# Row statistics of a sandwich layer: inverse roots as a power on GpSimd in place of Newton steps on VectorE

## The edit

The Newton sequence leaves VectorE, with the integer start value, the two steps, the mask product and the bias product. VectorE now stops at the variance plus epsilon in column 14 (the factor 256 that the Newton form carried is gone) and signals one of four new semaphores. GpSimd raises that column to the power -0.5 with a tensor-tensor operation against a column of -0.5, multiplies by the mask where there is one, forms the bias, and signals the semaphore that ScalarE already waited for. GpSimd's queue, which held only the residual adds and the loads of weights, now holds the roots too, in the order in which VectorE makes the statistics. The K and V loads stay ahead of all of them.

```diff
+            pool.memset(half, -0.5).then_inc(s_half, 1)
             for j in range(8):
                 pool.dma_start(out=K_sb[:, j * 4096:(j + 1) * 4096],
...
+            def root(st, done, mask=None):
+                nonlocal roots
+                r, b = st[:, 20:21], st[:, 21:22]
+                pool.tensor_tensor(out=r, in0=st[:, 14:15], in1=half, op=ALU.pow
+                                   ).then_inc(s_root, 1)
+                roots += 1
+                pool.wait_ge(s_root, roots)
+                if mask is not None:
+                    pool.tensor_tensor(out=r, in0=r, in1=mask, op=ALU.mult).then_inc(s_root, 1)
+                    roots += 1
+                    pool.wait_ge(s_root, roots)
+                pool.tensor_scalar(out=b, in0=st[:, 12:13], scalar1=r, scalar2=-1.0,
+                                   op0=ALU.mult, op1=ALU.mult).then_inc(done, 1)
...
+            def out_root(u):
+                pool.wait_ge(s_vy, u + 1)
+                root(sto[u % 2], s_yst)
...
+                for w in range(NT[c]):
+                    if w >= 1:
+                        attn_root(c, w - 1)
+                    for i in ln1_during(c, w):
+                        ln1_root(c + 1, i)
+                    if w >= 1:
+                        residual(BASE[c] + w - 1)
+                        ln2_root(c, w - 1)
...
             for u in range(32):
+                out_root(u)
                 pool.wait_ge(s_x1b[u % 4], 16 * (u // 4 + 1))
                 pool.wait_ge(s_z, u + 1)
                 pool.tensor_tensor(out=x1b[u % 4], in0=x1b[u % 4], in1=zb[u % 2], op=ALU.add
                                    ).then_inc(s_out, 1)
...
-            def scale_bias(st, sem_done, mask=None):
...
-                stepped(dve.tensor_scalar(out=sh.bitcast(I32), in0=v.bitcast(I32), scalar1=1,
-                                          scalar2=None, op0=ALU.logical_shift_right))
-                stepped(dve.tensor_scalar(out=y0.bitcast(I32), in0=sh.bitcast(I32),
-                                          scalar1=-1.0, scalar2=float(MAGIC),
-                                          op0=ALU.mult, op1=ALU.add))
-                stepped(dve.scalar_tensor_tensor(out=a, in0=y0, scalar=v, in1=y0,
-                                                 op0=ALU.mult, op1=ALU.mult))
-                stepped(dve.scalar_tensor_tensor(out=y1, in0=a, scalar=-3.0, in1=y0,
-                                                 op0=ALU.add, op1=ALU.mult))
-                stepped(dve.scalar_tensor_tensor(out=a2, in0=y1, scalar=v, in1=y1,
-                                                 op0=ALU.mult, op1=ALU.mult))
-                stepped(dve.scalar_tensor_tensor(out=r, in0=a2, scalar=-12.0, in1=y1,
-                                                 op0=ALU.add, op1=ALU.mult))
-                if mask is not None:
-                    stepped(dve.tensor_tensor(out=r, in0=r, in1=mask, op=ALU.mult))
-                dve.scalar_tensor_tensor(out=b, in0=st[:, 12:13], scalar=-1.0, in1=r,
-                                         op0=ALU.mult, op1=ALU.mult).then_inc(sem_done, 1)
...
                 moments(st, zb[u % 2])
-                stepped(dve.tensor_scalar(out=st[:, 14:15], in0=st[:, 13:14],
-                                          scalar1=4 * EPS, scalar2=256.0,
-                                          op0=ALU.add, op1=ALU.mult))
-                scale_bias(st, s_yst)
+                dve.tensor_scalar(out=st[:, 14:15], in0=st[:, 13:14], scalar1=4 * EPS,
+                                  scalar2=None, op0=ALU.add).then_inc(s_vy, 1)
```

More of the change, by code:

```diff
@@ L100, in build_program @@
         s_step = sem("dve_step")
+        s_v1, s_vp, s_v2, s_vy = (sem("ln1_var"), sem("attn_var"), sem("ln2_var"),
+                                  sem("out_var"))
+        s_half, s_root = sem("minus_half"), sem("pool_step")
         s_ln1, s_post, s_ln2 = sem("ln1_scale"), sem("attn_scale"), sem("ln2_scale")
@@ L119, in build_program @@
         sto = [sb(ctx, f"sto_{i}", [128, 24], F32) for i in range(2)]
+        half = sb(ctx, "half", [128, 1], F32)
         l2e = sb(ctx, "l2e", [128, 4], F32)
@@ L312, in residual @@
                                    ).then_inc(s_x1, 1)
[L314 to L322, removed]
+            roots = 0
@@ new lines, in ln1_root, with attn_root, ln2_root @@
+            def ln1_root(c, i):
+                n = BASE[c] + i
+                pool.wait_ge(s_v1, n + 1)
+                root(st1[n % 2], s_ln1)
+            def attn_root(c, t):
+                n = BASE[c] + t
+                pool.wait_ge(s_vp, n + 1)
+                root(stp[n % 2], s_post)
+            def ln2_root(c, t):
+                n = BASE[c] + t
+                pool.wait_ge(s_v2, n + 1)
+                if t >= TILES[c]:
+                    pool.wait_ge(s_msk, 16)
+                root(st2[n % 2], s_ln2, msk_sb[:, 0:1] if t >= TILES[c] else None)
@@ new lines, in out_root, with load_weights @@
+            def out_root(u):
+                pool.wait_ge(s_vy, u + 1)
+                root(sto[u % 2], s_yst)
+            def load_weights():
+                pool.wait_ge(p_s, NSB * NCH)
+                for name, dram, dst in (("k", wkT, Wk_sb), ("r", wrT, Wr_sb), ("v", wvT, Wv_sb)):
+                    for h in range(2):
+                        pool.dma_start(out=dst[:, h * 4096:(h + 1) * 4096],
+                                       in_=dram[h * 128:(h + 1) * 128, :]).then_inc(s_w[name][h], 16)
@@ new lines, in pool_program @@
+            pool.wait_ge(s_half, 1)
+            for i in range(NT[0]):
+                ln1_root(0, i)
+            for c in range(NCH):
+                if c > 0:
+                    attn_root(c - 1, NT[c - 1] - 1)
+                    residual(BASE[c] - 1)
+                    ln2_root(c - 1, NT[c - 1] - 1)
+                if c == NCH - 1:
+                    load_weights()
+                for w in range(NT[c]):
[6 more added lines that the diff above has]
+                        ln2_root(c, w - 1)
@@ L323, in pool_program @@
+            attn_root(NCH - 1, NT[-1] - 1)
+            residual(NTALL - 1)
+            ln2_root(NCH - 1, NT[-1] - 1)
             for u in range(32):
+                out_root(u)
                 pool.wait_ge(s_x1b[u % 4], 16 * (u // 4 + 1))
@@ L560, in stepped @@
                 dve.wait_ge(s_step, step)
-            def scale_bias(st, sem_done, mask=None):
-                v, sh, y0 = st[:, 14:15], st[:, 15:16], st[:, 16:17]
-                a, y1, a2 = st[:, 17:18], st[:, 18:19], st[:, 19:20]
-                r, b = st[:, 20:21], st[:, 21:22]
-                stepped(dve.tensor_scalar(out=sh.bitcast(I32), in0=v.bitcast(I32), scalar1=1,
-                                          scalar2=None, op0=ALU.logical_shift_right))
-                stepped(dve.tensor_scalar(out=y0.bitcast(I32), in0=sh.bitcast(I32),
-                                          scalar1=-1.0, scalar2=float(MAGIC),
-                                          op0=ALU.mult, op1=ALU.add))
-                stepped(dve.scalar_tensor_tensor(out=a, in0=y0, scalar=v, in1=y0,
-                                                 op0=ALU.mult, op1=ALU.mult))
-                stepped(dve.scalar_tensor_tensor(out=y1, in0=a, scalar=-3.0, in1=y0,
-                                                 op0=ALU.add, op1=ALU.mult))
-                stepped(dve.scalar_tensor_tensor(out=a2, in0=y1, scalar=v, in1=y1,
-                                                 op0=ALU.mult, op1=ALU.mult))
-                stepped(dve.scalar_tensor_tensor(out=r, in0=a2, scalar=-12.0, in1=y1,
-                                                 op0=ALU.add, op1=ALU.mult))
-                if mask is not None:
-                    stepped(dve.tensor_tensor(out=r, in0=r, in1=mask, op=ALU.mult))
-                dve.scalar_tensor_tensor(out=b, in0=st[:, 12:13], scalar=-1.0, in1=r,
-                                         op0=ALU.mult, op1=ALU.mult).then_inc(sem_done, 1)
             def moments(st, src):
@@ L597, in ln1_stats @@
                 moments(st, xa[n % 2])
-                stepped(dve.tensor_scalar(out=st[:, 14:15], in0=st[:, 13:14], scalar1=EPS,
-                                          scalar2=256.0, op0=ALU.add, op1=ALU.mult))
-                scale_bias(st, s_ln1)
+                dve.tensor_scalar(out=st[:, 14:15], in0=st[:, 13:14], scalar1=EPS,
+                                  scalar2=None, op0=ALU.add).then_inc(s_v1, 1)
             def attn_stats(c, t):
@@ L608, in attn_stats @@
                 moments(st, ps_o[n % 2])
-                stepped(dve.tensor_scalar(out=st[:, 14:15], in0=st[:, 13:14], scalar1=256.0,
-                                          scalar2=l2e[:, t:t + 1], op0=ALU.mult, op1=ALU.add))
-                scale_bias(st, s_post)
+                dve.tensor_scalar(out=st[:, 14:15], in0=st[:, 13:14], scalar1=l2e[:, t:t + 1],
+                                  scalar2=None, op0=ALU.add).then_inc(s_vp, 1)
             def ln2_stats(c, t):
@@ L619, in ln2_stats @@
```

(7 more changed lines are left out.)

## What the kernel has to compute

```python
def _layernorm(x, axis=-1, eps=1e-5):
    m = jnp.mean(x, axis=axis, keepdims=True)
    v = jnp.var(x, axis=axis, keepdims=True)
    return (x - m) / jnp.sqrt(v + eps)
...
def _L0_attn_ref(inputs, key_param_tokens, value_param_tokens):
    scores = jnp.einsum('bld,sd->bls', inputs, key_param_tokens)   # D = 1024, S = 4096
    g = jax.nn.gelu(scores, approximate=False)
    l2 = jnp.linalg.norm(g, axis=-1, keepdims=True)
    w = g / l2 * jnp.sqrt(jnp.asarray(g.shape[-1], g.dtype))
    return jnp.einsum('bls,sv->blv', w, value_param_tokens)
...
    xr = mu_r * x + (1.0 - mu_r) * x_prev
    xk = mu_k * x + (1.0 - mu_k) * x_prev
    r = jax.nn.sigmoid(jnp.einsum('btc,dc->btd', xr, W_r))
    k = jnp.einsum('btc,dc->btd', xk, W_k)
    k_act = jnp.square(jax.nn.relu(k))
    out = r * jnp.einsum('btc,dc->btd', k_act, W_v)
...
x = x + _layernorm(_L0_attn_ref(_layernorm(x, axis=-1), key_tokens, value_tokens), axis=-1)
x = x + _layernorm(_L0_ffn_ref(_layernorm(x, axis=-1), W_r, W_k, W_v, mu_r, mu_k), axis=-1)
```

## Baseline

| what | before |
|---|---|
| time, median (lowest) | 1305.54 us (1305.53) |
| profiled execution: its time / its span | 1304.13 us / 1303.1 us |
| spans of the 8 cores | 1300.1 to 1303.1 us |
| TensorE busy | 1241.9 us, 95% of the span |
| VectorE busy | 925.6 us, 71% |
| ScalarE busy | 423.7 us, 33% |
| GpSimd busy | 170.8 us, 13% |
| chain that ended last | TensorE 93%, VectorE 3%, DMA 2% |

### One profiled run, no edit

How to read it: one execution, slowest core, us unless ns; L and a number is a source line. 1 busy time by engine, 2 the same in 40 slices (tenths; PEclk the granted TensorE clock), 3 DMA queues, 4 the chain that set the end, 5 groups by cost and what they waited for, 6 DMA issues and landing times.

```text
span 1303.1 us, 20168 instructions; the slowest of 8 cores (1300.1 to 1303.1 us)
## 1 busy us (share of the span) xinstructions
PE 1241.9 (95%) x6050; PEld 588.4 (45%) x6050; DVE 925.6 (71%) x2230; ACT 423.7 (33%) x584; POOL 170.8 (13%) x94
## 2 busy tenths in 40 slices
PE   0699999999999999999999999999998999999996
PEld 0244455454554554444444444444443444444442
DVE  2476587488686886976787687587758777877745
ACT  1332242142332423322422332242143344434442
POOL 2000100100101001002001100100112222322222
PEclk9999999999999999999999999999999999999998
DMA  9998321321403314113204403323964544344231
GB/s 174 198 178 145 107 97 34 106 81 33 144 19 87 109 37 127 56 50 113 97 1 127 124 10 85 101 75 53 192 174 133 124 123 147 115 130 124 89 130 65
DMA packets 95451, 133.99 MB, mean 103 GB/s; under 512 B 67552, under 2 KB 67552, under 8 KB 92528
## 3 DMA queue, kind: packets, MB, share of 16 engines
q1 hardware_dynamic: 92176, 109.64, 27.9%
q0 software_dynamic: 3168, 23.07, 10.7%
HBM read 97.53 MB, written 42.21 MB: 107 GB/s over the span
## 4 chain that ended last, share of the span: by engine, by line
PE 93%; DVE 3%; DMA 2%; issue 1%; ACT 0%; POOL 0%; another core or an unknown queue 0%; DVEq 0%; ACTq 0%; POOLq 0%; SPq 0%
PE ps_o L401 35%; PE ps_s L357 34%; PE ps_k L417 8%; PE ps_v L447 8%; PE ps_r L432 8%; DMA xa<-xin 2%; DVE xrT L689 1%; DVE zb L699 0%; DVE sto L587 0%; DVE sto L588 0%; POOL x1b L326 0%; DVE st L587 0%; DVE st L588 0%; ACT ln1T L468 0%
## 5 line engine op out<-in xcount | busy, mean ns | idle before, releaser
L401 PE MATMUL ps_o<-V_sb,gT 128*128 128x512 bf16 x2112 | 460.4, 380 | 2.4 <-DMA V_sb<-vv 2.4
L357 PE MATMUL ps_s<-ln1T,K_sb 128*128 128x512 bf16 (+2 forms) x2304 | 446.5, 357 | 1.4 <-ACT ln1T L468 1.4
L357 PEld LDWEIGHTS ps_s<-ln1T,K_sb 128*128 128x128 bf16 x2304 | 225.9, 98 | 220.9 <-issue 4.4
L401 PEld LDWEIGHTS ps_o<-V_sb,gT 128*128 128x128 bf16 x2112 | 206.3, 98 | 250.4 <-issue 4.6
L501 ACT ACTIVATE gT<-ps_s 128x512 bf16<-128x512 f32 (+2 forms) x288 | 158.1, 549 | 272.8 <-PE ps_s L357 272.6
L636 DVE TENSOR_TENSOR tmp<-gT 128x512 f32<-128x512 bf16 (+2 forms) x279 | 188.1, 676 | 54.1 <-ACT gT L501 34.5
L311 POOL TENSOR_TENSOR yb<-yb,xr 128x1024 f32<-128x1024 f32 x33 | 78.9, 2392 | 828.3 <-ACT yb L479 828.3
L644 DVE TENSOR_TENSOR acc<-acc,tmp 128x512 f32<-128x512 f32 (+2 forms) x279 | 177.1, 635 | 0.9
L417 PE MATMUL ps_k<-xkT,Wk_sb 128*128 128x512 bf16 x512 | 113.7, 383 | 3.7 <-ACT rl L528 3.7
L447 PE MATMUL ps_v<-Wv_sb,kaT 128*128 128x512 bf16 x512 | 115.7, 379 | 0.0
L432 PE MATMUL ps_r<-Wr_sb,xrT 128*128 128x512 bf16 x512 | 115.7, 379 | 0.0
(11 more groups left out here) (68 smaller groups left out, 623.8 us busy)
## 6 DMA issues: line engine op xcount, KB each, us to landing
xa<-xin SPq DMA_DIRECT2D x32, 512.0 KB, 5.3
xr<-xin SPq DMA_DIRECT2D x32, 512.0 KB, 4.3
x1s<-yb SPq DMA_DIRECT2D x32, 512.0 KB, 2.9
x1b<-x1s SPq DMA_DIRECT2D x32, 512.0 KB, 3.2
out<-x1b SPq DMA_DIRECT2D x32, 512.0 KB, 2.6
ln2d<-ln2b SPq DMA_DIRECT2D x33, 256.0 KB, 2.0
K_sb<-kT POOLq DMA_DIRECT2D x8, 1024.0 KB, 37.3
V_sb<-vv POOLq DMA_DIRECT2D x8, 1024.0 KB, 89.1
```

Of the source, the lines that this page charges most:

```text
L357: i = pe.matmul(ps_s[use % 3][:, 0:COLS[c]], K_sb[:, o + d * 512:o + d * 512 + 128], ln1T[:, d * 512:d * 512 + COLS[c]], start=(d == 0), s ...
L401: i_ = pe.matmul(ps_o[n % 2][:, h * 512:(h + 1) * 512], gT[:, s * 512 + o:s * 512 + o + 128], V_sb[:, s * D + h * 512:s * D + (h + 1) * 51 ...
```

## Expected

The prediction took TensorE to bound the kernel. Terms of -3.7 us (feed-forward wait), -1.0 us (tail) and 0 for start and attention summed to -4.7 us, 1305.5 to 1300.8 us; it predicted 1301.0 us, between 1298.5 and 1305.0 us.

## Measured

About level: a run takes 0.49% less time than it did.

The change takes half a per cent off: the ratio of the times is 0.9951, with a 95% interval of 0.9937 to 0.9965, which is 6.4 us (4.6 to 8.2) of 1305.5 us. The changed kernel took 1299.16 to 1300.26 us. Executions in which a die ran at a lower clock are left out of every ratio here.

The account below looks back on a forecast made before the run.

Parts of the forecast that it names:

- The wait: TensorE's 3.7 us wait before the second feed-forward chunk's K product, behind a late scale and bias, goes: -3.7 us.
- How the wait is covered: Two Newton sequences gone ahead of the third feed-forward tile and a third shortened, about 5 us, cover the 3.7 us.
- The tail: Last tile's Newton sequence lies bare on the path: 2.0 us against 1.0 us for GpSimd's pair, -1.0 us.
- The start: Roots behind sixteen K and V loads may shift first scores a microsecond either way; TensorE's 2.4 us V wait absorbs it: 0.
- The attention: In the attention, the time freed on VectorE lies off the path: 0.
- The slow power: Feed-forward: power and product take 5.5 us, GpSimd paces at 7.9 us, 31 tiles lose 1.0 us each: 1332 us; chance 0.03.

## Afterwards

### Why the prediction was right, and which terms were off

The main cause of the measured 6.4 us is one place. In the kernel before, at the step from the first to the second feed-forward chunk, VectorE was late with the third gated tile's scale and bias, as ahead of it stood two Newton sequences of 2.0 us each, and two mixes (the blends of rows with the rows before them, for the next chunk) that GpSimd's add prolonged by 2.1 us each; ScalarE's next ReLU stood behind it, and TensorE stood 3.7 us before the second chunk's K product. On the longest cores this cost about 5.5 us, because TensorE came out of the wait at a lower clock (4.2 us on the five cores whose clock stayed at its full level); the remaining 0.86 us is the tail. With the statistics of only the first two of the 32 gated tiles moved to GpSimd, the time from the first K product to the end fell from 349.4 us on the longest core of before to 343.8 to 344.1 us on all cores, and the whole change gave 343.0 us.

- **The wait: the right place, the term too small.** The prediction took 3.7 us off, the length of the wait. With the wait taken away it measured 349.4 - 343.9 = 5.5 us on the longest core. The 1.85 us more are the K product behind the wait: 48 matmuls took 12.21 us in place of 10.36, some 1.7 us of it by a granted clock of 0.75 to 0.79. This is the term that was mis-sized, and it accounts for the difference between the forecast 4.7 us and the measured 6.4 us; the interval of the measurement (4.6 to 8.2 us) holds both.
- **How the wait is covered: counted wrongly, with the same end.** The prediction counted two Newton sequences gone ahead of the third tile and the third one shortened, about 5 us. The third chain is hardly shorter there: from the end of the variance to ScalarE's start at 1000.61 and 996.68 us it took 2.43 us before and takes 2.13 us after, since beside the mixes the power takes 0.92 and the product 0.80 us. What it did not see is that VectorE also lost 4.2 us in two mixes that ran beside GpSimd's residual add, up to 2.84 us each in place of 0.74. Either of the two reliefs is enough: holding the add off the mixes was run by itself; taking the Newton steps away was run with 3.35 of those 4.2 us kept, and by an estimate it would just do with all of them. With every Newton step left on VectorE and the add of three tiles merely held until the mixes are done, the kernel took 0.9950 of the time of before; with the Newton steps of two tiles gone and most of the meeting kept by an extra add, 0.9958; with both reliefs, 0.9951. VectorE was some 4 us late for one deadline and was relieved of 8 us; the surplus is spent in its own waits for TensorE (0.86 and 0.94 us ahead of two tiles) and in a scale that comes earlier than it is needed.
- **The tail: right.** Forecast -1.0 us, measured -0.86 us; GpSimd's pair, put at 1.0 us, took 0.98 us in the tail (1291.67 to 1292.65 us).
- **The start: no cost seen, but not for the reason given.** The prediction let the wait for V take up any shift. The first K product came at 953.1 us on the mean of the cores before and 953.7 us after, with a spread of 951.5 to 956.2 us after. The wait for V cannot take up a shift everywhere: it occurs on only four of the eight cores of before, and on the slowest core V came at 119.2 us before and at 120.7 us after, with waits of 2.4 and 3.4 us. With the feed-forward statistics put back and only the attention's moved, so with the same start on GpSimd, the mean is 952.5 us: the single executions that were traced do not show that the later roots at the start cost anything.
- **The attention: right behind its first chunk.** From the second chunk's first score to the feed-forward both kernels take 789.66 to 789.67 us on each core, with most of the attention's 99 Newton sequences gone there. With only these 99 moved, the wait of the K product was 3.8 us on every core, and the time was 0.9985 of before, 2 us less (0.8 to 3.3); where they lie was not found.
- **The slow power: did not happen.** The fear was that power, product and add take more of GpSimd than the 6.9 us that TensorE spends on a tile. In the slowest of the 32 tiles they take 0.98 + 0.17 + 1.29 + 2.51 = 4.95 us.

### What to carry to other kernels

Taking 179 us of work from an engine that is 71% busy moved the end by 6.4 us, and two of 131 statistics were worth 5.5 us of it: look for the one deadline that the engine misses, and size the relief by that. Before moving arithmetic away, look there for operations that take longer than their usual time; here a wait of one line on GpSimd brought nearly as much as the whole change. And price a wait of TensorE with the matmuls behind it: compare them with the same product at another place.

### What the runs showed of the hardware that was not expected

- A 128x512 bfloat16 mix of VectorE with two inputs in SBUF takes 0.74 us, and up to 2.84 us while GpSimd adds two 128x1024 float32 tiles; statistics (0.69 us) and a gate with an input in PSUM (1.22 us) are not prolonged beside the same add.
- GpSimd's power of one column takes 0.55 us with VectorE idle and 0.92 us beside the mixes, the bias product 0.26 and 0.80 us. From the end of the variance to ScalarE that is 1.22 us in the tail but 2.13 us beside the mixes, as long as the Newton sequence took in the tail of before (2.08 us).
- A wait of 3.7 us cost TensorE up to 1.85 us more behind it in the trace of before, with a lower clock on three cores of eight; with only the attention statistics moved, a wait of 3.8 us cost 1.5 to 3.0 us more, with a lower clock on all eight.
